# Expert results scattered into two token tables of a decoder layer, in place of a slot table that is gathered

**Profile.** How to read it: one execution, slowest core, us unless ns; L and a number is a source line. 1 busy time by engine, 2 the same in 40 slices (tenths; PEclk the granted TensorE clock), 3 DMA queues, 4 the chain that set the end, 5 groups by cost and what they waited for, 6 DMA issues and landing times. The chain is left out here.

```text
span 243.0 us, 7244 instructions
## 1 busy us (share of the span) xinstructions
PE 187.6 (77%) x2434; PEld 159.0 (65%) x2437; DVE 182.4 (75%) x426; ACT 114.9 (47%) x374; POOL 119.1 (49%) x215
## 2 busy tenths in 40 slices
PE   5889999999999989978757878799999999700000
PEld 1778778878778777866636344799999999600000
DVE  6178999999999999899985783577777777614543
ACT  2666777878777777755321201344444444200000
POOL 0372575576887888424126014363634441067761
PEclk9999999999999999999996779999999999965555
DMA  5799950000000000000007401121112222111112
GB/s 187 219 272 399 314 156 3 4 3 0 5 3 4 3 3 0 4 1 3 3 4 229 116 0 35 32 55 54 53 55 43 43 43 43 31 44 54 53 34 86
DMA packets 20409, 16.36 MB, mean 67 GB/s; under 512 B 2360, under 2 KB 17280, under 8 KB 20384
## 3 DMA queue, kind: packets, MB, share of 16 engines
q1 hardware_dynamic: 18608, 12.80, 17.3%
q0 software_dynamic: 1344, 2.76, 5.2%
q10 hardware_dynamic: 432, 0.46, 0.6%
HBM read 12.08 MB, written 3.93 MB: 66 GB/s over the span
## 5 line engine op out<-in xcount | busy, mean ns | idle before, releaser
L482 POOL DMA_INDIRECT early<-xm_scratch,tok_i x26 | 26.7, 1026 | 43.4 <-DMA early<-xm_scratch,tok_i 26.4
L919 DVE TENSOR_REDUCE smax<-score 128x16 f32<-128x1024 f32 x24 | 29.0, 1208 | 6.5 <-PE score L562 6.5
L389 POOL TENSOR_TENSOR k<-kt,cst 128x512 f32<-128x512 f32 x24 | 25.2, 1050 | 16.2 <-ACT kt L796 16.2
L806 ACT ACTIVATE pt_sb<-bank 128x512 f32<-128x512 f32 x48 | 26.1, 594 | 14.5 <-PE bank L505 14.5
L926 DVE TENSOR_TENSOR s_sb<-score,smax 128x1024 f32<-128x1024 f32 x24 | 29.4, 1224 | 0.8
L505 PE MATMUL bank<-cst,s_sb 128*128 128x128 f32 x192 | 25.7, 276 | 0.0
L562 PE MATMUL score<-k,q 64*128 64x256 f32 x192 | 24.9, 376 | 0.0
L936 DVE RECIPROCAL rsum<-bank 128x128 f32<-128x128 f32 x24 | 22.8, 950 | 1.8 <-PE bank L600 1.6
L505 PEld LDWEIGHTS bank<-cst,s_sb 128*128 128x128 f32 x192 | 20.8, 140 | 2.5 <-issue 2.3
L723 PE MATMUL bank<-w,pt_sb 128*128 x160 | 22.1, 282 | 0.0
L819 ACT ACTIVATE vbd<-bank 64x64 f32<-64x64 f32 x96 | 20.8, 217 | 1.7
(11 more groups left out here) (169 smaller groups left out, 385.5 us busy)
## 6 DMA issues: line engine op xcount, KB each, us to landing
w_up<-in_L_ffn_W SPq DMA_DIRECT2D x2, 2048.0 KB, 12.9
w<-in_L_ffn_W SPq DMA_DIRECT2D x8, 256.0 KB, 5.1
y_scratch<-eo SPq DMA_DIRECT2D x1, 1536.0 KB, 6.9
y_scratch<-eo SPq DMA_DIRECT2D x10, 128.0 KB
early<-in_x SPq DMA_DIRECT2D x1, 512.0 KB, 6.9
early<-in_ctx SPq DMA_DIRECT2D x1, 512.0 KB, 3.5
xm_scratch<-xm SPq DMA_DIRECT2D x8, 64.0 KB, 1.7
out<-x SPq DMA_DIRECT2D x8, 64.0 KB, 1.6
```

The costliest lines, as they stand in the source:

```text
L389: g.tensor_tensor(k2[:, n % 3, :, :, :], kt[:, n % 2, :].rearrange("c (b u k) -> c b u k", b=2, u=1).to_broadcast([P, 2, NQ, S]), mask_p.r ...
L482: pool.indirect_dma_start(xg[:, j, :], None, xm_d[:, :], bass.IndirectOffsetOnAxis(ap=tok_i[:, j:j + 1], axis=0)).then_inc(g_gather, 16)
L806: A(pt_sb[:, b, :], ps_pt[b][:, :], ACT.Exp, scale=SCALE).then_inc(a_pt, 1)
L919: v.tensor_reduce(smax[:, :, :], score[:, :, :].rearrange("q b (p k) -> q b p k", k=S), AX.X, ALU.max).then_inc(d_mx, 1)
```

**Old kernel.**

| What | Value |
|---|---|
| median of the runs | 245.76 us |
| their range | 244.25 to 245.89 us |
| the profiled execution | 245.16 us, of which its span is 243.0 us |
| PE busy | 187.6 us (77%) |
| DVE busy | 182.4 us (75%) |
| ACT busy | 114.9 us (47%) |
| POOL busy | 119.1 us (49%) |
| mean granted TensorE clock | 0.921 of 2.4 GHz |

**Task.**

```python
logits = x @ router_w + router_b
topv, topi = jax.lax.top_k(logits, TOP_K)          # TOP_K = 2
topw = jax.nn.softmax(topv, axis=-1)
comb = jnp.einsum('bsk,bske->bse', topw, one_hot(topi, 8))
h1 = jnp.einsum('bsd,edf->ebsf', x, W1) + b1[:, None, None, :]
h2 = jnp.einsum('bsd,edf->ebsf', x, W2) + b2[:, None, None, :]
h = h2 * jax.nn.silu(h1)
eo = jnp.einsum('ebsf,efd->ebsd', h, W3) + b3[:, None, None, :]
return jnp.einsum('bse,ebsd->bsd', comb, eo)
```

**Change tried.** Five things are done.

The result of a tile is multiplied by its slots' gate weights when it leaves the matmul bank. For this the gates are split in three bf16 parts, brought into slot order by 16 one-hot products on TensorE (each 128x78), and summed to `g_slot`.

GpSimd scatters each tile's scaled result to HBM at once, by an indexed DMA, to row 2 * token + choice. Tiles of even number go to table one (`y_d[0]`), of odd number to table two. Both tables are cleared by two DMAs from a row of zeros (in place of the clearing of `eo` on VectorE); empty slots go to spare rows. Each token stands twice in `xm_d`, behind one row of zeros, so that one index serves both directions. The first 14 tiles (`SURE` is 7 pairs) are scattered by written-out code; a loop does those that follow, with the row numbers copied to `row_now` and the result to `eo_last`, after a wait for the scatter that used them last. The gathers run on one semaphore for even and one for odd tiles; ten are issued ahead, the others one behind each scatter.

After its table's last scatter, SyncE reads table one and ScalarE's queue table two, in four plain DMAs of 256 KB each. GpSimd adds the two rows of table one and `base` (`first_half`), VectorE the two rows of table two, and then both halves.

`last_scale` works on two tiles at a time, four times. SyncE and ScalarE share the writes of the output.

`pre_norm` runs an iteration later, for tile `it-4`, and one more iteration ends the pipeline. GpSimd's wait for `d_ra` in the third stage goes.

```diff
@@ tables @@
-        xm_d = nc.dram_tensor("xm_scratch", (NT * P, D), F32, kind="Internal").ap()
-        y_d = nc.dram_tensor("y_scratch", (NJ * P, D), F32, kind="Internal").ap()
+        xm_d = nc.dram_tensor("xm_scratch", (2 * NT * P + 1, D), F32, kind="Internal").ap()
+        y_d = [nc.dram_tensor("y_scratch_" + k, (SPARE + P, D), F32, kind="Internal").ap() for k in "ab"]
+        y_row = [y[0:SPARE, :].rearrange("(t q k) e -> q t k e", q=P, k=2) for y in y_d]
@@ SyncE @@
-            sp.wait_ge(c_zero, 10)
-            sp.dma_start(y_d.rearrange("(a q) e -> q a e", q=P), eo[:, :, :]).then_inc(y_zero, 16)
+            sp.wait_ge(c_zero, 8)
+            sp.dma_start(xm_d[0:1, :], zero_row[0:1, 0, :]).then_inc(y_zero, 16)
+            for y in y_d:
+                sp.dma_start(y[0:SPARE, :].rearrange("(a q) e -> q a e", q=P),
+                             zero_row[:, :, :].to_broadcast([P, SPARE // P, D])).then_inc(y_zero, 16)
...
-            with sp.Fori(0, last + 1) as i:
-                sp.wait_ge(d_eo, 2 * i + 2)
-                sp.dma_start(y_d.rearrange("(a q) e -> q a e", q=P)[:, bass.ds(i * 2, 2), :],
-                             eo[:, bass.ds(i * 2, 2), :]).then_inc(y_out_s, 16)
+            sp.wait_ge(g_sc[0], last * 16 + 16)
+            for t in range(0, NT, 2):
+                sp.dma_start(ya[:, t:t + 2, :, :], y_row[0][:, t:t + 2, :, :]).then_inc(g_yg[t], 16)
@@ GpSimd @@
-            for j in range(NG):
+            def gather(i, u):
+                if i >= 1:
+                    pool.wait_ge(g_got[u], 16 * i)
+                j = 2 * i + u
                 pool.indirect_dma_start(xg[:, j, :], None, xm_d[:, :],
-                                        bass.IndirectOffsetOnAxis(ap=tok_i[:, j:j + 1], axis=0)).then_inc(g_gather, 16)
-                if j % 2 == 1:
-                    pool.wait_ge(g_gather, 16 * (j + 1))
+                                        bass.IndirectOffsetOnAxis(ap=tok_i[:, j:j + 1], axis=0)).then_inc(g_got[u], 16)
...
+            for i in range(5):
+                gather(i, 0)
+                gather(i, 1)
+            pool.wait_ge(d_row, 2)
+            for i in range(SURE):
+                for u in range(2):
+                    j = 2 * i + u
+                    pool.wait_ge(d_eo, j + 1)
+                    if i >= 1:
+                        pool.wait_ge(g_sc[u], 16 * i)
+                    scatter(u, row_i[:, j:j + 1], eo[:, j, :] if j < NE_KEPT else eo_last[:, u, :])
+                    gather(i + 5 + (i >= 4), u)
+                    if i == 3:
+                        gather(9, u)
...
-            pool.wait_ge(y_out_s, last * 16 + 16)
-            g.tensor_tensor(all_in[:, :], half_neg[:, :], half_neg[:, :], ALU.mult).then_inc(g_all, 1)
-            pool.wait_ge(g_all, 1)
-            for t in range(NT):
-                for k in range(2):
-                    pool.indirect_dma_start(yg[:, 2 * t + k, :], None, y_d[:, :],
-                                            bass.IndirectOffsetOnAxis(ap=slot_i[:, k, t:t + 1], axis=0)).then_inc(g_yg[t], 16)
-            last_scale(0, NT - 1)
-            last_scale(NT - 1, NT)
+            all_done()
+            with pool.Fori(SURE, last + 1) as i:
+                for u in range(2):
+                    pool.wait_ge(g_sc[u], 16 * i)
+                    pool.wait_ge(g_all, 2 * i + u + 1 - 2 * SURE)
+                    pool.wait_ge(d_eo, 2 * i + 1 + u)
+                    all_done()
+                    pool.wait_ge(y_zero, 48)
+                    scatter(u, row_now[:, u:u + 1], eo_last[:, u, :])
+            def first_half(k):
...
+                g.tensor_tensor(acc[:, t:t + 2, :], ya[:, t:t + 2, 0, :], ya[:, t:t + 2, 1, :], ALU.add).then_inc(g_part, 1)
+                pool.wait_ge(g_part, k + 1)
+                g.tensor_tensor(acc[:, t:t + 2, :], acc[:, t:t + 2, :], base[:, t:t + 2, :], ALU.add).then_inc(g_half, 1)
@@ VectorE, pipeline and routing @@
-                if STEPS <= it:
-                    v.memset(eo[:, 8 * (it - STEPS):8 * (it - STEPS) + 8, :], 0.0).then_inc(c_zero, 1)
                 rope(it - 4)
-                pre_norm(it - 3)
+                pre_norm(it - 4)
...
+            v.tensor_tensor(hi_g[:, :, :, :], hi_hot[:, :, :].rearrange("q c (u j) -> q c u j", u=1).to_broadcast(part),
+                            gate_p[:, :, :].rearrange("q r (c u) -> q c r u", u=1).to_broadcast(part),
+                            ALU.mult).then_inc(d_gp, 1)
@@ VectorE, loop @@
+                if not kept:
+                    dve.wait_ge(g_sc[1], 16 * i)
+                    last_row(1, 2 * i + 1)
                 dve.wait_ge(pe_e, 2 * i + 2)
-                keep_out(1, 2 * i + 1)
+                if kept:
+                    keep_out(1, 2 * i + 1)
+                else:
+                    keep_last(1, 2 * i + 1)
@@ VectorE, end @@
+            for t in range(0, NT, 2):
+                add_choices(t)
+                add_base(t)
+                spread(t)
+                spread(t + 1)
+                mean_var(t)
+                mean_var(t + 1)
+                if t == NT - 4:
+                    normalise(0)
+                    normalise(1)
+            for t in range(2, NT):
+                normalise(t)
```

More of the change, by code:

```diff
@@ L170, in decoder_kernel @@
         tok_i = sb("tok_i", [P, NG], I32)
+        spare = sb("spare", [P, NG])
+        zero_row = sb("zero_row", [P, 1, D])
+        row_now = sb("row_now", [P, 2], I32)
+        row_i = sb("row_i", [P, NG], I32)
+        gate_r = sb("gate_r", [P, 2, 2 * NT])
+        gate_p = sb("gate_p", [P, 3, 2 * NT], BF16)
+        hi_g = sb("hi_g", [P, 2 * NT, 3, NG], BF16)
+        g_slot = sb("g_slot", [P, NG])
         xs = sb("xs", [P, 2, P])
@@ L500, in _ @@
+            for k in range(NT // 2):
+                last_scale(k)
         @block.tensor
@@ L696, in _ @@
             keep_busy(18)
+            ps_gate = bank[6][:, 0:3 * NG]
+            pe.wait_ge(d_gp, 1)
+            for c in range(2 * NT):
+                k = mm(ps_gate, lo_hot[:, c, :], hi_g[:, c, :, :].rearrange("q r j -> q (r j)"),
+                       start=(c == 0), stop=(c == 2 * NT - 1))
+            k.then_inc(pe_gate, 1)
             ps_h1, ps_h2 = [bank[0], bank[2]], [bank[1], bank[3]]
@@ L908, in _ @@
                 copy_slots(1)
+            act.wait_ge(g_sc[1], last * 16 + 16)
+            for t in range(0, NT, 2):
+                act.dma_start(yb[:, t:t + 2, :, :], y_row[1][:, t:t + 2, :, :]).then_inc(g_yg[t + 1], 16)
+            for t in range(1, NT, 2):
+                act.wait_ge(d_fin, t + 1)
+                act.dma_start(out.rearrange(tiles, c=2)[:, t, :], y_out[:, t, :]).then_inc(out_done, 16)
         @block.vector
@@ L1142, in keep_out, with last_row, keep_last @@
                 v.tensor_scalar(eo[:, bass.ds(j, 1), :].rearrange("q a e -> q (a e)"), ps_e[u][:, 0:D],
-                                0.0, None, ALU.add).then_inc(d_eo, 1)
+                                g_slot[:, bass.ds(j, 1)], None, ALU.mult).then_inc(d_eo, 1)
+            def last_row(u, j):
+                v.tensor_copy(row_now[:, u:u + 1], row_i[:, bass.ds(j, 1)]).then_inc(d_row, 1)
+            def keep_last(u, j):
+                v.tensor_scalar(eo_last[:, u, :], ps_e[u][:, 0:D], g_slot[:, bass.ds(j, 1)], None,
+                                ALU.mult).then_inc(d_eo, 1)
             dve.wait_ge(in_moe, MOE_LOADS)
@@ L1150, in _ @@
             load_up(1, eb)
-            dve.wait_ge(g_gather, 32)
+            for u in range(2):
+                dve.wait_ge(g_got[u], 16)
             take_slots(0)
-            dve.wait_ge(g_gather, 64)
+            slot_rows()
+            slot_gates()
+            dve.wait_ge(d_gate, 1)
+            for u in range(2):
+                dve.wait_ge(g_got[u], 32)
             dve.wait_ge(pe_xgt, 1)
@@ L1168, in _, with turn_of @@
             keep_out(0, 0)
-            with dve.Fori(0, last) as i:
+            def turn_of(i, kept):
                 ea, eb = pair_of(i + 2)
-                dve.wait_ge(g_gather, 32 * i + 96)
+                for u in range(2):
+                    dve.wait_ge(g_got[u], 16 * i + 48)
                 dve.wait_ge(pe_xgt, i + 2)
@@ L1182, in _ @@
                 hidden(1, 8 * i + 12)
+                if not kept:
+                    dve.wait_ge(g_sc[0], 16 * i + 16)
+                    last_row(0, 2 * i + 2)
                 dve.wait_ge(pe_e, 2 * i + 3)
-                keep_out(0, 2 * i + 2)
+                if kept:
+                    keep_out(0, 2 * i + 2)
+                else:
+                    keep_last(0, 2 * i + 2)
                 dve.wait_ge(d_hh, 8 * i + 16)
                 load_up(1, eb)
-            dve.wait_ge(pe_e, 2 * last + 2)
@@ L1188, in _ @@
[L1188 to L1196, removed]
+            with dve.Fori(0, SURE - 1) as i:
+                turn_of(i, True)
+            with dve.Fori(SURE - 1, last) as i:
+                turn_of(i, False)
+            dve.wait_ge(g_sc[1], 16 * last)
```

(25 more changed lines are left out.)

88 lines of the change are left out of this document (67 added, 21 removed).

**After the run.** Change in run time: -4.0%.

The changed kernel takes 235.25 us (median of 10 runs, 233.99 to 236.47), the kernel before 244.91 us (10 runs, the three of the table among them). The ratio is 0.960, with an interval of 0.957 to 0.963: 9.7 us faster. The forecast was 232.5, in a range of 229.5 to 237, with 230.5 to 234.5 as its own spread. Its profiled execution has a span of 233.3 us, 9.7 less than the 243.0 before, so the two traces can be compared stage by stage, each stage between the same instructions.

A forecast was written before the change was run, and what follows sets the result against it. TensorE was taken to bound the expert loop, VectorE the third attention stage, serial gathers the end. Terms -4.0 + 0.1 + 0 + 0.2 - 9.3 = -13.0 on 243.0 led to 232.5 us, range 229.5 to 237.

The forecast's parts named there:

- rival (a): Expert loop: making scatter indices costs 1.7 us beside VectorE's copies, so GpSimd sets the loop; +4, 236.5 us; chance 0.15.
- the sum: All terms: -13.0 on a span of 243.0 gives 230.0; 232.2 with 2.16 outside it; 232.5 as median.
- The loop: Expert loop: scatter plus gather 2.85 us a tile on GpSimd, just under the 2.90 pace; +0.2 us, bounds 0 and +4.
- The steps and the drain: Third attention stage: late product and no clearings save 2.3 us over four steps and 1.7 after the last `smax`; -4.0.
- The routing: Routing, up to the token numbers: `hi_p` becomes a product of two tensors, +0.1 us at most.
- The way into the loop: Before the expert loop: first `xs` later, second gather pair landing earlier; start 0.6 earlier to 0.5 later, taken as 0.
- The end: After the last result: scatters and plain table reads replace 16 serial gathers; 22.4 us for 31.7, -9.3, bounds -11.5 and -6.

The follow-up runs named there:

- the tables in turn: Changed kernel with the two caught-up gathers spread apart, plus SyncE's last three table-one reads held until table two's last scatter: 232.89 us, ratio 0.949.
- six fillers: Changed kernel with the two caught-up gathers spread apart, plus three filler matmuls on TensorE ahead of each of the last two `xm` transposes: 231.38 us, ratio 0.941.
- both kernels with fillers: Changed kernel with gathers spread apart and six fillers, 231.38 us; the same plus the tables in turn, 230.61 us, ratio 0.938.

**Why the prediction was right, and where it was not.**

The direction and the place of the gain were right, and the time lies in the range. Two terms were mis-sized by 3.4 us together, and the time is 2.7 above the forecast: outside the forecast's own spread, and nearer to the 236.5 of rival (a), whose cause was not there. So that the range held is in part luck. The last step of the sum is also off by itself: 230.0, 2.16 and 0.6 make 232.8, not 232.5.

**The loop** is the step that failed: "The two gathers caught up at the fourth pair put GpSimd 2.5 us behind" and "I take +0.2" stood for 5.5 us behind and a loop 3.0 us longer. I had counted their work and not looked at what each waits for, though the diff shows `wait_ge(g_got[u], 16 * i)` ahead of each gather, had the 2.8 us of a landing, and the gather at 193.03 in the earlier trace rows had waited 3.08 us for the one before it. Rival (a) named the right queue and the right place with the wrong cause: an indexed write costs 0.97 to 1.00 us in fourteen of twenty cases, beside 0.95 for an indexed read, and lands in 2.2 to 2.5 (medians by line). With the wait taken out the loop is at +0.3, close to the +0.2 of the sum. So without that wait the margin of VectorE's wait for a scatter was enough. It was also wider than forecast: the 0.35 added to each scatter for VectorE's copies fell on few of them, and where neither was disturbed a scatter and a gather took 2.56 us and not 2.85, beside a pace of 2.90.

**The steps and the drain.** The four steps were forecast at 17.6 and took 17.55, but by two errors that cancel. The 5.27 each of the kernel before was an average of 6.45, 4.04 and 5.33, and its 4.04 lies below the 4.31 that the forecast took for TensorE's round, so 4.4 for every step could not hold. The last three were 0.8 us shorter together, and the first was 0.7 longer, because the key expansion met `rope_b`; the forecast named the expansion as what comes late next, but only for `xm`. The drain was forecast at 9.8 and took 10.3. That the clearings are free by themselves, and cost 0.9 us only once the product is late, the forecast had not told apart.

**The routing** missed 0.6 us: `hi_p` took 0.15 more (0.59 for 0.44), the last transpose of `xm` 0.14 more, and the router's sixteen products took 3.42 us for 3.00, since the clock was at 0.5 for all of them and in the kernel before fell in their midst. The forecast has nothing of the clock. That the change caused this is not shown: with the product at its old place they took 3.42 as well, and in the version with the tables in turn, which has the late product, 2.98.

**The way into the loop** came out right by its number, with the first `xs` 6.7 us behind `tok_i` for 5.6 before, and the second 0.2 earlier. Its step was not: the second pair was to land 1.2 us earlier. The third gather did start earlier, but took 2.21 us for 0.95 while VectorE ran `hi_g` and the first weight copies (144.59 to 147.38); that these held it up was not tried.

**The end** was right in its sum, by two errors that cancel. The first read of table two landed 5.7 us after its issue and not 3.6, at 220.2 for 218.7. That it lies behind all four reads of table one accounts for 0.8 us of this, by the run with the tables in turn; the rest is open. From there VectorE needed 9.6 us to the end of its last normalisation and not 11.6. The term mis-sized is the pair of tiles: 1.5 us without exclusion, as in the run without GpSimd's additions, and not 1.96, which makes 1.7 us over four pairs; the exclusion took 1.2 for 1.5. The last inverse roots were hidden behind the six last normalisations, 1.82 us together for a forecast of 1.75. Why the reads are slower than the 290 GB/s of the earlier trace rows while two queues read, was not tried; they moved 180 to 352 GB/s in the slices of 1 us from 214 to 221.

The Trainium skill, SBUF — State Buffer, section "SBUF: two separate sides", has VectorE with two SBUF inputs and GpSimd exclude each other. The trace agrees: 0.85 and 0.83 for 0.42, and all 0.42 once GpSimd's additions were out. Its rule that a VectorE copy in a two-port mode keeps GpSimd from writing descriptors until about 115 ns behind its end would give 1.50 us for the scatter at 178.76, by an estimate, which began 0.26 into a copy of 0.70; it took 1.30. The scatter at 184.31 began 0.01 into a copy of 0.75 and took 0.99. Fourteen of the twenty took no more than 1.00.

**What to carry to other kernels.**

When a queue of DMAs is limited by semaphores, cost each issue by what it waits for as well as by its work: two on one semaphore in a row turn a 1.25 us issue into 2.7 us here, and the bill comes some pairs later, at whoever reuses a buffer. The same two issues, spread over neighbouring places, cost at most a tenth of that in the loop, 0.3 us for 3.0. And look at the granted clock in the gap between two dense stages: six fillers in idle time gave 1.5 us, beside 9.7 for the whole rewrite.

**What the runs showed of the hardware that was not expected.**

TensorE was idle for 0.9 to 1.0 us ahead of each of the last two transposes of the changed kernel, and the granted clock fell to 1.2 GHz between them; the last one took 0.47 us for 0.33. In six kernels without fillers the clock was at 1.2 GHz for all of the router's products (3.42 us); in the other two it fell only while they ran (2.98 us, with the same idle times, and 3.00 us in the kernel before). In both kernels with fillers they took 1.91 us. GpSimd's product of one column, beside VectorE's weight copy, took 0.56 to 0.65 us and not 0.20: one of them ran from 210.06 to 210.70, the copy from 209.96 to 210.66. So even the smallest GpSimd instruction can be held up by such a copy, and one stands ahead of each scatter of the last pairs.
